# A recommendation tower on one core: another order of the last steps, and ids laid out with a gap

### Which function is being tuned?

```python
e = jnp.stack([tbl_0[ids[:, 0]], tbl_1[ids[:, 1]], ..., tbl_25[ids[:, 25]]], axis=1)
all_vecs = jnp.concatenate([dense_proj[:, None, :], e], axis=1)          # [2048, 27, 128]
interactions = jnp.einsum('bnd,bmd->bnm', all_vecs, all_vecs)
rows, cols = np.triu_indices(27, k=1)
z = jnp.concatenate([dense_proj, interactions[:, rows, cols]], axis=1)   # 128 + 351
h = jnp.concatenate([z, dense_proj], axis=1)
h = jnp.maximum(h @ W_top1 + b_top1, 0.0)                                # 607 -> 512
h = jnp.maximum(h @ W_top2 + b_top2, 0.0)                                # 512 -> 256
y = h @ W_top3                                                           # 256 -> 1
```

### What was edited?

It does two things. The tile `spread`, which holds the broadcast ids, gets rows of 258 elements in place of 256, and the ids of the step with the tables 19, 20 and 21 (number 2 in STEPS, the third wide step) are stored in three rows with a gap of two elements, so that VectorE's input is three pieces of 256 and not one run of 768. Its output and all other steps stay as they were. And in the end of PLAN, `split` of the last unit but one moves ahead of the first `dense` part, its first three `hidden1` parts each come earlier (before group 2, between groups 2 and 3, and right behind group 3), and the `dense` parts 1 to 3 of the last unit come later, among the last products.

```diff
--- before.py
+++ after.py
@@ -25,6 +25,9 @@
 HALF_CHUNKS = STEPS[0][1] // 2
 WIDEST = max(len(fs) for fs, _ in STEPS)
 SPREAD_SLOTS = 2
+
+APART = (2,)
+ROW_APART = COLS + 2
 HOT_SLOTS = 3
 
 SELECTIONS = [(0, FIRST_TABLE), (1, FIRST_TABLE), (0, NEXT_TABLES), (1, NEXT_TABLES)]
@@ -230,12 +233,13 @@
         out += weave(chunks_of(i, 0) + chunks_of(i, 1), first)
         out += weave(chunks_of(i, 3) + chunks_of(i, 2), second)
     t, unit = TILES - 1, last - 1
+
     out += [("group", t, 0)] + products_of(t - 1, (0, 1)) + [("hidden2", last - 2, 1)]
-    out += products_of(t - 1, (2, 3)) + [("copy", t - 1, 0), ("dense", last, 0)]
+    out += products_of(t - 1, (2, 3)) + [("copy", t - 1, 0)] + split_of(unit) + [("dense", last, 0)]
     out += products_of(t - 1, (4, 5)) + [("group", t, 1)] + products_of(t - 1, (6, 7)) + [("copy", t - 1, 1)]
-    out += split_of(unit) + [("group", t, 2), ("dense", last, 1), ("hidden1", unit, 0), ("group", t, 3)]
-    out += [("hidden1", unit, 1)] + products_of(t, (0, 1)) + [("dense", last, 2)] + products_of(t, (2, 3))
-    out += [("copy", t, 0), ("dense", last, 3)] + products_of(t, (4, 5)) + [("hidden1", unit, 2)]
+    out += [("hidden1", unit, 0), ("group", t, 2), ("hidden1", unit, 1), ("group", t, 3)]
+    out += [("hidden1", unit, 2)] + products_of(t, (0, 1)) + [("dense", last, 1)] + products_of(t, (2, 3))
+    out += [("copy", t, 0), ("dense", last, 2)] + products_of(t, (4, 5)) + [("dense", last, 3)]
     out += products_of(t, (6, 7)) + [("copy", t, 1), ("hidden1", unit, 3), ("last_split", 0)]
     out += [("hidden2", unit, 0), ("hidden2", unit, 1), ("last_split", 1)]
     out += [("last_hidden1", 0), ("last_split", 2), ("last_hidden1", 1), ("last_hidden1", 2)]
@@ -276,7 +280,7 @@
         row8_i, row10_i = sb("row8_i", [P, 8], i32), sb("row10_i", [P, 10], i32)
         row8, row10 = sb("row8", [P, 8]), sb("row10", [P, 10])
         ids_all = sb("ids_all", [P, TILES, FEATURES], i32)
-        spread = sb("spread", [P, SPREAD_SLOTS, WIDEST * COLS], i32)
+        spread = sb("spread", [P, SPREAD_SLOTS, WIDEST * ROW_APART], i32)
         onehot = sb("onehot", [P, HOT_SLOTS, WIDEST * COLS], f32r)
         hi8, lo8 = sb("hi8", [P, 9, 8 * D], f32r), sb("lo8", [P, 9, 8 * D], f32r)
         hi10, lo10 = sb("hi10", [P, 10 * D], f32r), sb("lo10", [P, 10 * D], f32r)
@@ -396,6 +400,8 @@
             n = len(STEPS[SELECTIONS[u][1]][0])
             place = PLACE_OF[u]
             if place < SPREAD_SLOTS:
+                if SELECTIONS[u][1] in APART:
+                    return spread[0:partitions, place, :].rearrange("p (n b) -> p n b", b=ROW_APART)[:, 0:n, 0:COLS]
                 at = STEP_AT[SELECTIONS[u][1]] * COLS if u < NDIVIDED else 0
                 ids = spread[0:partitions, place, at:at + n * COLS]
             elif place == SPREAD_SLOTS + 1:
```

### Where does the old version spend its time?

How to read it: one execution, slowest core, us unless ns; L and a number is a source line. 1 busy time by engine, 2 the same in 40 slices (tenths; PEclk the granted TensorE clock), 3 DMA queues, 4 the chain that set the end, 5 groups by cost and what they waited for, 6 DMA issues and landing times.

```text
span 370.1 us, 13968 instructions
## 1 busy us (share of the span) xinstructions
PE 344.6 (93%) x6164; PEld 310.2 (84%) x6164; DVE 217.2 (59%) x441; ACT 198.2 (54%) x339; POOL 268.5 (73%) x276
## 2 busy tenths in 40 slices
PE   4989999988999999999999999999999999985986
PEld 3879888887888998899989999999989988864776
DVE  5898987753743666367546666457646557413142
ACT  4567655655736366464556366455556356446231
POOL 6887777777777777777777777778777787778230
PEclk9999999999999999999999999999999999999899
DMA  7968434424423334243343344333444332323010
GB/s 188 228 181 233 143 109 131 110 75 103 121 70 104 86 104 102 72 111 80 97 116 98 75 113 109 87 93 80 111 100 102 97 89 70 70 66 73 10 23 3
DMA packets 23105, 37.30 MB, mean 101 GB/s; under 512 B 6657, under 2 KB 14725, under 8 KB 23044
## 3 DMA queue, kind: packets, MB, share of 16 engines
q0 software_dynamic: 8576, 16.89, 17.8%
q1 hardware_dynamic: 11012, 11.64, 12.8%
q10 hardware_dynamic: 3456, 7.87, 7.2%
HBM read 33.27 MB, written 0.01 MB: 90 GB/s over the span
## 4 chain that ended last, share of the span: by engine, by line
PE 54%; POOL 26%; issue 10%; DVE 5%; DMA 3%; ACT 2%; SPq 1%; ACTq 0%; DVEq 0%
PE bank_s L519 29%; POOL gathered L489 26%; PE bank_g L567 8%; PE bank_t L549 5%; PE bank_m L586 4%; PE bank_m L629 3%; DVE onehot L801 2%; PE bank_m L575 2%; DVE lo L784 1%; DMA vecs<-products 1%; PE bank_g L536 1%; PE bank_s L629 1%; DMA products<-in_tbl 1%; PE bank_s L586 1%; ACT vecs L654 1%
## 5 line engine op out<-in xcount | busy, mean ns | idle before, releaser
L489 POOL DMA_INDIRECT gathered<-in_tbl,ids_all x256 | 260.7, 1019 | 79.0 <-issue 77.1
L519 PE MATMUL bank_s<-onehot,hi 125*128 125x256 f32 x656 | 175.1, 303 | 4.6 <-DVE onehot L801 2.2
L801 DVE TENSOR_SCALAR onehot<-spread,row 125x768 fp32r<-125x768 int32 (+2 forms) x262 | 131.4, 534 | 57.1 <-PE bank_s L519 51.0
L519 PE MATMUL bank_s<-onehot,lo 125*128 125x256 f32 x656 | 163.6, 284 | 0.0
L519 PEld LDWEIGHTS bank_s<-onehot,hi 125*128 125x128 f32 x656 | 125.7, 192 | 12.2 <-DVE onehot L801 5.3
L519 PEld LDWEIGHTS bank_s<-onehot,lo 125*128 125x128 f32 x656 | 126.2, 192 | 0.7 <-issue 0.3
L654 ACT ACTIVATE vecs<-bank_t 128x512 f32<-128x512 f32 x64 | 77.9, 1217 | 52.1 <-PE bank_t L549 44.5
L812 DVE COPY products<-bank_g 26x416 f32<-26x416 f32 x64 | 37.7, 589 | 53.1 <-PE bank_g L567 48.5
L567 PEld LDWEIGHTS bank_g<-vecs 128*26 128x26 f32 x4096 | 44.6, 103 | 20.2 <-issue 18.6
L567 PE MATMUL bank_g<-vecs 128*26 128x26 f32 x4096 | 54.8, 191 | 4.5 <-issue 3.7
L654 ACT ACTIVATE vecs<-bank_s 128x256 f32<-128x256 f32 (+1 forms) x112 | 48.6, 605 | 11.8 <-PE bank_s L519 11.5
(11 more groups left out here) (67 smaller groups left out, 199.7 us busy)
## 6 DMA issues: line engine op xcount, KB each, us to landing
spread<-in_ids_select ACTq DMA_DIRECT2D x18, 384.0 KB
gathered<-in_tbl,ids_all POOLq DMA_INDIRECT x256
products<-in_tbl SPq DMA_DIRECT2D x8, 448.0 KB
dense<-in_dense_t SPq DMA_DIRECT2D x8, 128.0 KB, 3.2
packed<-products SPq DMA_DIRECT2D x14, 64.0 KB
products<-in_w_pairs SPq DMA_DIRECT2D x1, 768.0 KB, 5.7
spread<-in_ids_select ACTq DMA_DIRECT2D x6, 128.0 KB
packed<-products SPq DMA_DIRECT2D x42, 4.5 KB
```

The source lines that it names most:

```text
L489: pool.indirect_dma_start(out=gathered[:, t % 2, SLOT_OF_GROUP[g] + j, :], out_offset=None, in_=tables[f - 1][:, :], in_offset=bass.Indire ...
L519: last = nc.tensor.matmul(dst[:, at:at + COLS], part[0:SEL_P, c * D:(c + 1) * D], onehot[0:SEL_P, slot, column + j * COLS:column + (j + 1) ...
L801: nc.vector.tensor_scalar(onehot[0:SEL_P, slot, column:column + n * COLS].rearrange("p (k b) -> p k b", k=n), ids_of(u, SEL_P), rows[0:SEL ...
```

### What were the times without the change?

| | |
|---|---|
| median of 3 runs | 369.36 us (368.49 to 371.7) |
| the profiled execution | 371.95 us, span 370.1 us |
| TensorE busy (matmuls) | 344.6 us, 93% |
| GpSimd busy | 268.5 us, 73% |
| VectorE busy | 217.2 us, 59% |
| ScalarE busy | 198.2 us, 54% |
| granted TensorE clock, mean | 0.995 |

### What happened to the run time?

Change in run time: +0.73%.

The kernel became slower: 373.31 us median of 19 runs (370.57 to 376.81), against 370.4 us before (19 runs, 368.22 to 371.77). The ratio is 1.0073 with a 95% interval of 1.0054 to 1.0091. The times are medians of all executions; the ratios and their intervals leave out the slow ones, more than 1.5% above the fastest of their kernel, one of the 19 here. The profiled execution has a span of 372.4 us (370.1 before), with the same mean granted clock, 0.995.

A forecast was written before the change was run, and what follows sets the result against it. The prediction took GpSimd's gathers to bound the last 150 us and TensorE's own work the time before; 369.4 us less 1.0 for quicker gathers and 1.0 for the order at the end gave 367.4 us, range 365.0 to 370.3.

The forecast's parts named there:

- TensorE, which VectorE leads by three chunks, should not notice: Third wide step: VectorE's slower comparisons were to cost TensorE nothing, as VectorE works three chunks ahead.
- The rival in the prediction: Third steps: VectorE falls behind, late columns and copies cost half a microsecond in each of eight, giving 371.4 us; no own chance.
- The size of the comparison: VectorE's 768-element comparison in the third step, 630 ns before, was estimated at about 850 ns with the gap.
- one-at-a-time rate: VectorE's gapped comparisons: elements go one at a time, a slope of about 1 ns an element.
- The gathers pace the last 150 us, so quicker ones bring 1.0 us: After 216 us GpSimd's gathers set the time; three third-step passes hold about 1.0 us of excess that the gap removes.
- the forecast 2.0: Whole kernel: the predicted gain in us, 1.0 from quicker gathers and 1.0 from the order at the end.
- The order at the end brings 1.0 us: After the last group: a hidden1 part of 1.63 us leaves, a dense part of 0.63 comes, so 1.0 us less.

The follow-up runs named there:

- early part: The new order with the gap only in the third steps of pairs 0 to 2, against the kernel before: 371.86 us (1.0005), and in a second set 370.71 us (1.0006).

### Why was the prediction wrong?

It forecast 367.4 us, a little faster; measured were 373.31 us, 0.73% slower than before, outside its range of 365.0 to 370.3.

**The main cause.** The gap makes VectorE's 768-column comparisons in the third step (the one whose ids have the gap) take 1.00 us in place of about 0.63, and in the first three pairs TensorE waits for them. In pairs 0 and 1 VectorE has next to no idle time: it splits tables and weights between the comparisons, and TensorE takes 29.11 us for the stretch in place of 25.93. In pair 2 the three splits of the first unit stand between three comparisons, TensorE's waits for the splits grow from 0.38, 0.21 and 0.25 us to 1.46, 0.57 and 0.64 us, and the granted clock falls to its lower level behind them: 22.29 us in place of 20.30. Together that is 5.2 us in the profiles, of which the end of the kernel gives a part back. With the gap left out of these three pairs, and all else as after the change, the kernel took 368.51 us, 0.39% less than before. With it left out of pair 2 alone it took 370.96 us, beside 372.84 us for the whole change in the same rounds.

**"TensorE, which VectorE leads by three chunks, should not notice".** The prediction put TensorE's wait for the slower comparisons at nothing. This is the step that failed. It holds in pairs 3 to 6, where other work of TensorE stands between the chunks: 193.41 us from pair 3 to pair 7's third step, 193.20 before. It doesn't hold in the first three pairs, where TensorE already had to wait for VectorE before, and the prediction gave no row of these pairs for it. The rival in the prediction named the right mechanism, late columns and late work of VectorE behind them, and its 371.4 us lay nearer; but it spread the cost evenly, half a microsecond in each of eight steps, where it is 3.2 us in two steps, 2.0 in the third, next to nothing in the next four, and about a microsecond again in pair 7 (see what stays open).

**The size of the comparison.** It was put at 850 ns: the 362 ns of the 256-column form and nearly 1 ns for each of 512 further elements. The runs show 1.00 us. The 768 elements in 630 ns are 0.82 ns each, so they came faster than the 1 ns an element of the forecast's one-at-a-time rate, not "under one element per cycle". Before the change the forms with 256, 512 and 768 columns took 362, 498 and 630 ns, 0.52 to 0.53 ns an element more each time, so the form it started from is a quick one itself, and the 256 elements in it were priced too low. The Trainium skill, in "VectorE: DVE Perf Modes", section "Mode 2×_2P — use both read ports for one tensor", says that a one-source operation gives two results a cycle if the outermost dimensions of source and destination that aren't 1 are even, or odd and the same size in both. The trace agrees: one run of 768 takes 0.61 us, three rows of 256 written to one run of 768 take 0.93 to 1.00 us. No run gave the output the same gap or read an even number of rows, so the rule itself isn't tested here.

**The gathers pace the last 150 us, so quicker ones bring 1.0 us.** The pace was right for the kernel before, though "nearly all at 0.94 us" was too smooth a reading: of the 96 gathers from 216 us on, 22 took over 1.00 us. The quicker gathers came as well: with the gap only in pairs 3 to 7, all 33 gathers there that overlap a slow comparison and no quick one took 0.94 to 0.96 us, while 34 of the 77 that overlap a quick one took over 1.00 us. The Trainium skill, in "SBUF — State Buffer", section "Who interferes with whom", says that VectorE in a two-port mode and GpSimd block each other for a whole instruction. The trace agrees with it in these gathers. The gain was somewhat smaller than forecast: in the trace before, the 21 gathers that overlap the last three third steps hold about 0.7 us above 0.944 us each, not 1.0. The sums of all 256 gathers can't show it, as they scatter by more: 260.7 us before, 256.7 and 259.7 us in two profiles of the whole change, and 256.4 us with only eight slow comparisons, those of pair 2. In the kernel after nothing came of it, as TensorE was now late: it waited 5.8 us for gathers before and not at all after. Where TensorE wasn't late, with the gap only in pairs 3 to 7, the kernel was 0.39% faster than before, 1.4 us beside the forecast 2.0. How much of that is the gathers' isn't shown, as the interval (0.9928 to 0.9994) overlaps that of the new order alone.

**The order at the end brings 1.0 us.** The idea was right for a TensorE that waits for its last groups. With the new order alone the last copy came 7.0 us behind the last group in place of 9.3. Of these 2.3 us about 1.4 are the clock (the `hidden1` part behind the last group took 1.69 us in place of 3.06), which leaves 0.9 for the order, near the forecast 1.0. In the timed runs it showed as 0.9 us, not clear of noise (370.08 us, 0.9976, interval 0.9948 to 1.0005); four of these twelve executions had a mean clock of 1.00, as the profiled one. On top of the gap it brought nothing that can be measured: the gap alone took 372.51 us. TensorE hardly waited for its last groups any more (0.88 us in the profile of the gap alone, not at all after the whole change), so there was little idle time for the moved work.

**Why the parts don't add up.** Before, TensorE had several microseconds of slack against the gathers at the end. From the start of pair 7's third step to the end of the span it took 57.9 us before, and 51.7 to 53.1 us in five of the six profiles with the gap in pair 2, and 53.8 us in the sixth. Part of this can be the new order, with which alone it took 54.5 us; but with the gap alone and the old order it took 51.8 us. The slack swallows either early loss: with the gap only in pairs 0 and 1 the kernel took 369.39 us, with it only in pair 2 369.5 us, both below before. It doesn't swallow both and what scatters on top of them. With the gap in pairs 0 to 2 only, 371.86 and 370.71 us were measured, in two sets of runs.

**What stays open.** With the gap in pairs 0 to 2 only the kernel came out at 1.0005 and 1.0006 of before, the whole change at 1.0073 and 1.0042. So the third steps of pairs 3 to 7 may cost something once TensorE is late, though they cost nothing while it isn't. In pairs 3 to 6 the traces show none of it: from pair 3 to pair 7's third step TensorE takes 192.7 to 193.6 us with the gap there and TensorE late, and 191.7 to 195.1 us without. In pair 7's third step they show something: with the new order it took 14.0 to 14.2 us from its first to its last matmul in the four profiles with slow comparisons there, and 12.5 to 13.5 us in the five without (with the old order 12.4 with the gap, 12.0 before). All four have a wait of 0.29 to 0.60 us for a comparison there, which VectorE starts late, behind a copy of products. That is about a microsecond; where TensorE wasn't late, with the gap only in pairs 3 to 7, it still waited 0.63 us for its last gather afterwards, so it can have lost little by it in the end. The traces show another difference, at the very start: in both profiles of the whole change TensorE's first step starts at 9.55 and 9.44 us, in the profile of the kernel before and in the eight others at 7.6 to 8.5 us. The commands up to there are the same in all, so a cause in the change isn't known, and two profiles may be chance; but 1.4 us or so of late start, if the timed runs have it too, would be another part of what the whole lost beyond its early part. The intervals of whole and early part overlap in the runs made side by side, so scatter isn't ruled out.

### What carries over to other kernels?

Before an engine's instruction is made slower "because the engine has idle time", look at its idle time stage by stage: VectorE was busy 59% of the whole, but from 30 to 60 us it was busy 27.4 of 30 us, and in pair 2 it stood between two things that TensorE waits for. Ask also what is queued behind the slower instruction in the same engine's order, as it is often not its own result that comes late. And two changes that feed on the same slack, one by spending TensorE's idle time and one by filling it, can't be added up.

### What did the runs show of the hardware?

- A gap of two elements between rows, with three rows read and one run written, took the comparison from 0.61 to 0.99 us in the same place of the program; the 256-column form stayed at 0.36 to 0.37 us.
- GpSimd's gathers took 0.94 to 0.96 us under comparisons of this slow form, and over 1.00 us in 34 of 77 cases under quick ones (gap only in pairs 3 to 7).
- TensorE's granted clock fell from 2.4 to 1.2 GHz behind three waits of 1.46, 0.57 and 0.64 us with three matmuls after each. It fell between 105 and 111 us, behind the second or third of such waits, in all six profiles with slow comparisons in pair 2, and in none of the five without. Four transposes then took 1.06 us in place of 0.60. It fell in other places too, where the gap can't be the cause: at 93.0 us in the profile with the gap in pair 2 alone, ahead of its first slow comparison, and at 27.5 us in the one with the gap in pairs 0 and 1.
- With the new order alone, meant to move work, the clock also stayed up in the one profile taken: four transposes and nine matmuls behind the wait for the last group ran at the full clock, where before the change they ran at the lower one.
